# Counting edges for 64 targets by two source halves, each block's one-hots made by one tensor compare each

## The edit

Targets are counted in 20 windows of 64, each split by source halves of 625, so a window's 128 rows are (target, half) pairs and the moving one-hot has 625 columns. The three steps of a block are made by one compare for the target side (384 elements) and one for the source side (1875 elements), both of two tensors: a table of numbers, written by GpSimd, against the block's codes repeated along the free dimension. The one-hots are laid out with the three steps innermost, so TensorE reads them with a step of three elements. There are three sets of one-hots (the first block of a window always in the third) and two accumulators and output tiles. The preparation of the edge lists moves into the norm stage; every window is written out in the program, with a loop over the blocks behind its first one.

The diff, cut to its core (removed loops stand in the kernel above):

```diff
@@ -33,6 +33,13 @@
 EB = 375
 NEB = EDGES // EB
 SUB = EB // TOK
+STEPS = NEB * SUB
+WIN = 64
+SIDES = 2
+SIDE = N // SIDES
+NW = 20
+SETS = 3
+MID = SIDES * N // 2
 EPS = 1e-5
 FAR = 1.0e30
 MIX_HEADS, MIX_DIM = 8, 64
...
+class Edges:
+    def __init__(self, b, src, dst):
+        self.src, self.dst = src, dst
+        self.col = b.sb("g_col", [TOK, STEPS], F16)
+        self.code = b.sb("g_code", [TOK, STEPS], F16)
+        self.span_row = b.sb("g_span_row", [1, 2 * NW], I32)
...
+    def load(self, engine):
+        for w, edges in enumerate((self.src, self.dst)):
+            engine.dma_start(self.raw[:, w, :], edges.rearrange("(r e) -> r e", e=EB)).then_inc(self.loaded, 16)
+    def make_iotas(self, pool):
+        pool.iota(self.window[:, :], [[WIN - 1, 2]], base=0, channel_multiplier=WIN,
+                  allow_small_or_imprecise_dtypes=True).then_inc(self.iota_ready, 1)
+        pool.iota(self.block_no[:, :], [[1, NEB]], base=0, channel_multiplier=0,
+                  allow_small_or_imprecise_dtypes=True).then_inc(self.iota_ready, 1)
+    def make_codes(self, dve):
+        dve.wait_ge(self.loaded, 32)
+        self.link(dve, dve.tensor_copy(self.row[:, :, :], self.raw[:, :, :]))
+        dve.tensor_reduce(self.reach[:, 0:1], self.row[:, 1, :], AX.X, ALU.min).then_inc(self.reach_ready, 1)
+        dve.tensor_reduce(self.reach[:, 1:2], self.row[:, 1, :], AX.X, ALU.max).then_inc(self.reach_ready, 1)
+        self.link(dve, dve.tensor_scalar(self.upper[:, :], self.row[:, 0, :], float(SIDE), None, ALU.is_ge))
+        dve.scalar_tensor_tensor(self.code_row[:, 0, :], self.upper[:, :], -float(SIDE), self.row[:, 0, :],
+                                 ALU.mult, ALU.add).then_inc(self.code_ready, 1)
+        dve.scalar_tensor_tensor(self.code_row[:, 1, :], self.row[:, 1, :], float(SIDES), self.upper[:, :],
+                                 ALU.mult, ALU.add).then_inc(self.code_ready, 1)
+    def turn(self, pe, ident):
+        pe.wait_ge(self.reach_ready, 2)
+        for w in range(2):
+            ins = pe.matmul(self.reach_bank[0:NW, NEB * w:NEB * (w + 1)],
+                            self.reach[:, w:w + 1].to_broadcast([NEB, NW]), ident[0:NEB, 0:NEB],
+                            start=True, stop=True)
+        ins.then_inc(self.reach_spread, 1)
+        for w in range(2):
+            pe.wait_ge(self.code_ready, w + 1)
+            for k in range(SUB):
+                ins = pe.transpose(self.turn_bank[w][0:TOK, NEB * k:NEB * (k + 1)],
+                                   self.code_row[:, w, TOK * k:TOK * (k + 1)], ident[0:NEB, 0:NEB])
+            ins.then_inc(self.turned, 1)
...
+        dve.tensor_copy(self.span_int[:, :], self.span[:, :]).then_inc(self.span_ready, 1)
+        def by_step(bank):
+            return bank[0:TOK, 0:STEPS].rearrange("p (k r) -> p r k", k=SUB)
+        dve.wait_ge(self.turned, 2)
+        dve.tensor_copy(self.col[:, :].rearrange("p (r k) -> p r k", k=SUB), by_step(self.turn_bank[0]))
+        dve.tensor_scalar(self.code[:, :].rearrange("p (r k) -> p r k", k=SUB), by_step(self.turn_bank[1]), -float(MID), None,
+                          ALU.add)
+    def move_spans(self, sp):
+        sp.wait_ge(self.span_ready, 1)
+        sp.dma_start(self.span_row[0:1, :].rearrange("o (t k) -> o t k", k=2), self.span_int[:, :]
+                     ).then_inc(self.span_loaded, 16)
...
+            edges.move_spans(sp)
+            sp.wait_ge(edges.span_loaded, 16)
...
-            node_stats(dve, link, xrow, stats, mean_var, root_in, x_loaded).then_inc(var_ready, 1)
+            edges.make_codes(dve)
+            for t in range(4):
+                if t % 2 == 0:
+                    dve.wait_ge(x_loaded[t // 2], 16)
+                dve.bn_stats(stats[:, t, :], xrow[:, t, :])
+            edges.make_spans(dve)
+            node_stats(dve, link, xrow, stats, mean_var, root_in, x_loaded, 4).then_inc(var_ready, 1)
...
+            edges.load(act)
...
-def stage_count(nc, src, dst, ident, counts, fold_inputs, slots_in):
-
...
+    HALVES = (slice(0, 313), slice(313, SIDE))
+    PEEL = SETS - 1
...
-        src_hot = b.sb("c_src_hot", [TOK, SUB, NS], BF16)
-        dst_hot = b.sb("c_dst_hot", [TOK, SUB, TOK], BF16)
+        src_hot = b.sb("c_src_hot", [TOK, SETS, SIDE, SUB], BF16)
+        side_no = b.sb("c_side_no", [TOK, SIDE, SUB], F16)
+        dst_hot = b.sb("c_dst_hot", [TOK, SETS, P, SUB], BF16)
+        dst_no = b.sb("c_dst_no", [TOK, NW, P, SUB], F16)
-        count_out = b.sb("c_count_out", [TOK, NS], U16)
+        count_out = [b.sb(f"c_count_out{i}", [P, SIDE], U16) for i in range(2)]
-        acc = b.ps("c_acc", [P, NB, 512])
+        acc = [b.ps(f"c_acc{i}", [P, 2, 512]) for i in range(2)]
...
+        def span(engine, w):
+            first = engine.value_load(edges.span_row[0:1, 2 * w:2 * w + 1], min_val=0, max_val=NEB - 2)
+            stop = engine.value_load(edges.span_row[0:1, 2 * w + 1:2 * w + 2], min_val=2, max_val=NEB)
+            return first, stop
+        def windows(engine, start, block, end):
+            first, stop = span(engine, 0)
+            for w in range(NW):
+                start(w)
+                block(w, first, PEEL)
+                now, until = first + 1, stop
+                if w + 1 < NW:
+                    first, stop = span(engine, w + 1)
+                with engine.Fori(now, until) as r:
+                    block(w, r, r % 2)
+                end(w)
...
-            def store_counts(tiles):
-                with sp.Fori(tiles[0], tiles[-1] + 1) as t:
-                    sp.wait_ge(tile_copied, t + 2)
-                    sp.dma_start(counts[bass.ds(t * TOK, TOK), :], count_out[:, :]).then_inc(tile_stored, 16)
-
-            store_counts(range(NT))
-            sp.wait_ge(tile_stored, 16 * (NT + 1))
+            flat = counts.rearrange("n (s c) -> (n s) c", s=SIDES)
+            for w in range(NW):
+                sp.wait_ge(copied, w + 1)
+                sp.dma_start(flat[P * w:P * (w + 1), :], count_out[w % 2][:, :]).then_inc(stored[w % 2], 16)
+            for i in range(2):
+                sp.wait_ge(stored[i], 16 * NW // 2)
...
+            def numbers(w):
+                pool.iota(dst_no[:, w, :, :], [[1, P], [0, SUB]], base=P * w - MID, channel_multiplier=0,
+                          allow_small_or_imprecise_dtypes=True).then_inc(dst_no_ready, 1)
+            pool.iota(side_no[:, :, :], [[1, SIDE], [0, SUB]], base=0, channel_multiplier=0,
+                      allow_small_or_imprecise_dtypes=True).then_inc(dst_no_ready, 1)
+            numbers(0)
+            pool.memset(zeros[:, :], 0.0).then_inc(consts, 1)
+            for w in range(1, NW):
+                numbers(w)
+            pool.memset(zero_rows[:, :], 0.0).then_inc(consts, 1)
...
+            dve.reg_mov(serial, SUB)
+            dve.sem_inc(hot_used, 2 * SUB)
+            def start(w):
+                dve.wait_ge(dst_no_ready, w + 2)
+            def hot(w, r, ring):
+                at = ring if isinstance(ring, int) else bass.ds(ring, 1)
+                dve.wait_ge(hot_used, serial)
+                for to, number, code, n in ((dst_hot, dst_no[:, w, :, :], edges.code, P), (src_hot, side_no[:, :, :], edges.col, SIDE)):
+                    to = to[:, at, :, :]
+                    ins = dve.tensor_tensor(to if isinstance(ring, int) else to.rearrange("p o n k -> p (o n) k"), number,
+                                            code[:, bass.ds(r * SUB, SUB)].unsqueeze(1).to_broadcast([TOK, n, SUB]), ALU.is_equal)
+                ins.then_inc(hot_ready, 1)
+                dve.reg_add(serial, serial, SUB)
+            windows(dve, start, hot, lambda w: None)
...
+            for w in range(NW):
+                act.wait_ge(counted, w + 1)
+                if w >= 2:
+                    act.wait_ge(stored[w % 2], 16 * (w // 2))
+                for i, cols in enumerate(HALVES):
+                    ins = act.activation(count_out[w % 2][:, cols], acc[w % 2][:, i, 0:cols.stop - cols.start], ACT.Copy)
+                ins.then_inc(copied, 1)
...
+                    to, of = dst_hot[:, at, :, k], src_hot[:, at, :, k]
+                    if not isinstance(ring, int):
+                        to, of = to.rearrange("p o n -> p (o n)"), of.rearrange("p o n -> p (o n)")
+                    for i, cols in enumerate(HALVES):
+                        ins = pe.matmul(acc[w % 2][:, i, 0:cols.stop - cols.start], to, of[:, cols],
+                                        start=(ring == PEEL and k == 0) if isinstance(ring, int) else False, stop=False)
+                    ins.then_inc(hot_used, 1)
+            def end(w):
+                for i, cols in enumerate(HALVES):
+                    n = cols.stop - cols.start
+                    ins = pe.matmul(acc[w % 2][:, i, 0:n], zeros[:, 0:P], zeros[:, 0:n], start=False, stop=True)
+                ins.then_inc(counted, 1)
+            windows(pe, start, add, end)
...
@@ -2152,7 +2240,7 @@
 
 def gps_layer(nc, x, src, dst, gnn, mix, ffn, out):
```

(123 more changed lines are left out.)

55 lines of the change are left out of this document (3 added, 52 removed).

## What the kernel has to compute

```python
src = jnp.concatenate([_s, _d, _loop])      # 41250 edges, int32 in 0..1249
dst = jnp.concatenate([_d, _s, _loop])
_o = jnp.argsort(dst, stable=True)
src, dst = src[_o], dst[_o]
...
alpha = jnp.einsum('ehc,ehc->eh', q[dst], k[src]) / np.sqrt(OUT_DIM)
amax = jax.ops.segment_max(alpha, dst, num_segments=n)
ex = jnp.exp(alpha - amax[dst])
denom = jax.ops.segment_sum(ex, dst, num_segments=n)
attn = ex / denom[dst]
msg = attn[:, :, None] * v[src]
agg = jax.ops.segment_sum(msg, dst, num_segments=n).reshape(n, HC)
```

## The kernel as it stood

| | us |
|---|---|
| time, median of 3 (lowest to highest) | 2023.5 (2022.12 to 2023.55) |
| the profiled execution's own time | 2022.52 |
| its span in the profile | 2020.8 |
| count stage, first edge load issued | 232.73 |
| first source one-hot starts | 246.77 |
| last store of the counts issued | 495.93 |
| PE busy in the whole span | 1730.6 (86%) |
| DVE busy in the whole span | 1089.7 (54%) |

### One profiled run, no edit

The page is one execution under the profiler, slowest core; times in us unless marked ns, Lnnn a source line. Parts: engine busy times, 40 slices in busy tenths (PEclk is TensorE's granted clock), DMA queues, the critical chain, the costliest instruction groups (busy, mean ns, idle before and its releaser), DMA issues. The chain is left out here.

```text
span 2020.8 us, 27015 instructions
## 1 busy us (share of the span) xinstructions
PE 1730.6 (86%) x9318; PEld 1413.9 (70%) x9319; DVE 1089.7 (54%) x2321; ACT 460.6 (23%) x782; POOL 123.5 (6%) x133
## 2 busy tenths in 40 slices
PE   2889699997999989999999999999999504499983
PEld 2777445554788768898889889888999504388871
DVE  5425589997555335455544545455454534265645
ACT  1422100000333212122211222122121201255540
POOL 0000000000000004420000000000000001300005
PEclk8889799999899989999999999999999856699995
DMA  2100260000444233322111111121111162699975
GB/s 95 39 1 22 75 220 12 12 12 12 156 156 156 84 121 89 91 82 69 38 39 52 55 53 43 37 71 43 43 45 43 40 202 76 190 356 351 343 258 154
DMA packets 104616, 204.00 MB, mean 101 GB/s; under 512 B 10941, under 2 KB 11197, under 8 KB 104581
## 3 DMA queue, kind: packets, MB, share of 16 engines
q1 hardware_dynamic: 75053, 149.77, 22.2%
q10 hardware_dynamic: 18008, 35.29, 5.0%
q0 software_dynamic: 11520, 18.48, 3.4%
HBM read 153.51 MB, written 49.97 MB: 101 GB/s over the span
## 5 line engine op out<-in xcount | busy, mean ns | idle before, releaser
L366 PE MATMUL c_acc<-c_src_hot,c_dst_hot 125*125 125x418 bf16 x1071 | 222.2, 358 | 0.0
L317 DVE TENSOR_SCALAR c_src_hot<-c_node_no,c_edge_col 125x1254 bf16<-125x1254 f16 x357 | 193.7, 543 | 24.9 <-issue 24.1
L366 PEld LDWEIGHTS c_acc<-c_src_hot,c_dst_hot 125*125 125x125 bf16 x1071 | 119.1, 136 | 101.8 <-DVE c_dst_hot L319 85.2
L956 ACT ACTIVATE a_score<-a_score,a_shift 125x1254 f32<-125x1254 f32 x40 | 53.8, 1345 | 347.9 <-DVE a_shift L1034 347.9
L2055 PEld LDWEIGHTS e_mid_bank<-e_rows_t,e_weights 128*128 128x128 f32 x1024 | 120.6, 194 | 3.9 <-issue 0.6
L2055 PE MATMUL e_mid_bank<-e_rows_t,e_weights 128*128 128x98 f32 x1024 | 120.5, 277 | 0.0
L2002 DVE TENSOR_TENSOR e_down_lo<-e_weights,e_down_hi 128x512 fp32r<-128x512 f32 x128 | 79.9, 686 | 68.3 <-ACT e_down_hi L1960 68.2
L1106 PE MATMUL a_bank_c<-xnT_hi,a_query_w_hi 128*128 (+1 forms) x336 | 97.2, 289 | 8.6 <-DVE a_query_w_lo L1000 8.6
L1106 PE MATMUL a_bank_c<-xnT_lo,a_query_w_hi 128*128 (+1 forms) x336 | 95.2, 283 | 0.0
L1106 PE MATMUL a_bank_c<-xnT_hi,a_query_w_lo 128*128 (+1 forms) x336 | 94.9, 282 | 0.0
L319 DVE TENSOR_SCALAR c_dst_hot<-c_node_no,c_edge_col 125x125 bf16<-125x125 f16 x357 | 89.4, 251 | 0.0
(11 more groups left out here) (392 smaller groups left out, 3819.5 us busy)
## 6 DMA issues: line engine op xcount, KB each, us to landing
e_weights<-in_L_ffn_W SPq DMA_DIRECT2D x64, 1024.0 KB, 14.7
a_count<-counts_dram SPq DMA_DIRECT2D x40, 305.2 KB
a_hold<-hidden_dram ACTq DMA_DIRECT2D x20, 500.0 KB
hidden_dram<-a_hold ACTq DMA_DIRECT2D x20, 500.0 KB
slots_in_dram<-c_zero_rows SPq DMA_DIRECT2D x1, 6272.0 KB
e_rows<-slots_in_dram SPq DMA_DIRECT2D x32, 196.0 KB
slots_out_dram<-e_out ACTq DMA_DIRECT2D x32, 196.0 KB
query_fold<-query_fold_dram SPq DMA_DIRECT2D x5, 1024.0 KB
```

Of the source, the lines that this page charges most:

```text
L317: dve.tensor_scalar(src_hot[:, k, :], node_no[:, :], edge_col[:, 0, k, bass.ds(r, 1)], None, ALU.is_equal)
L366: ins = pe.matmul(acc[0:TOK, n, 0:BW], dst_hot[:, k, :], src_hot[:, k, BW * n:BW * (n + 1)], start=False, stop=False)
L956: act.activation(score[t][:, :], score[t][:, :], ACT.Exp, bias=shift[:, t:t + 1], scale=SCALE).then_inc(exp_done, 1)
```

## Forecast, written ahead of the run

VectorE was taken to bound the count stage: 246 us before, 197 after (187 for 129 blocks, 10 idle); with 11 gained and 3 lost by moving the setup, 57 us off gives 1966 us, range 1944 to 1998.

## On the chip

The kernel needs nearly the same time, 0.46% more.

| | before | after |
|---|---|---|
| time, median of 6 (lowest to highest), us | 2023.53 (2020.51 to 3032.56) | 2031.03 (2028.05 to 2035.37) |
| ratio to before, 95% interval | | 1.0046 (1.0032 to 1.0061) |
| the profiled execution, us | 2022.52 | 2035.37 |
| its span, us | 2020.8 | 2033.6 |
| granted clock of TensorE, mean of the span | 0.928 | 0.907 |

The change made the kernel slower by 0.46%, some 9 us. (One execution of before took 3032.56 us; the ratio leaves it out.) The stages lie as follows in the two profiled executions; the columns are start times in us.

The account below looks back on a forecast made before the run.

Parts of the forecast that it names:

- 1.45 was forecast: Count stage, one block on VectorE: 0.99 + 0.20 + 0.26 = 1.45 us, so 129 blocks take 187 us.
- a source compare as short as the forecast had assumed: Count stage, VectorE's compare of 1875 elements per block: 0.99 us, with fixed cost counted separately.
- 129 blocks of 375 edges in place of 119: Count stage: VectorE sets the pace; 20 windows make 110 + 19 = 129 blocks, 187 us.
- 0.53 ns an element for a compare of two 2-byte tensors: VectorE's one-hot compares: half the 4-byte cost of 1.05 ns an element, assumed because no row has it.
- fixed cost of 0.26 us a block: VectorE's two compares per block: 0.26 us beyond the element time, from 0.13 us fixed in a source one-hot.
- about 0.5 us idle per window: Count stage, window changes: second accumulator and early span loads leave about 0.5 us idle each, 10 us in all.
- TensorE's work to be hidden behind VectorE's: Count stage: TensorE's six products, at most 0.93 us a block, stay hidden while VectorE takes 1.45 us.
- six products of 313 columns at most 0.93 us: TensorE's work per block in the count stage, taken from 207 ns for 418 columns.
- the setup out of the stage: 14 us ahead of the first one-hot move into the norm stage: 11 us gained, about 3 lost by delaying x.
- a lower clock of TensorE: Count stage: at the lower level a block takes 1.6 us or more on TensorE; time about 1990 us.
- the compare at the 4-byte rate: Likeliest way to slower (chance of slower 0.11): compares over rows of three, 2.6 us a block, 340 us, about 2115 us.

## Looking back

### Why the prediction was wrong

The forecast was 1966 us, 57 us faster; the kernel became 0.46% slower (2031.03 against 2023.53). The main cause is that the count stage ran at the pace of a loop through both engines, which the forecast did not have: VectorE may run only two blocks ahead of TensorE, so compares, products and two hand-overs form a round trip of 3.88 us for two blocks, 1.94 a block where 1.45 was forecast. With three blocks allowed, and nothing else changed, a block took 1.71 us and the ratio to the kernel before fell from 1.0046 to 0.9906 (28 us). Two further terms were set too low. With the number tables taken off GpSimd's slow way of writing them the ratio fell to 0.9811 (19 us more), and with a source compare as short as the forecast had assumed (it left out the last 152 of each half's 625 sources) to 0.9687 (25 us more). That is 1960 us by the median before, and the forecast was 1966; its block took 1.48 us, the forecast's 1.45.

Point by point, in the profiled executions (12.8 us slower instead of 57 faster, 70 us to explain):

- The forecast had VectorE set the pace over 129 blocks of 375 edges in place of 119. The 129 blocks were right. Before the change VectorE did set it; after it, the loop through TensorE did.
- It took 0.53 ns an element for a compare of two 2-byte tensors. Wrong for this layout, and the first step that failed. The rate itself is right: compares of 1872 to 1875 elements in rows of 2, 4 or 6, or without rows, took 1.134 to 1.139 us. But in rows of three the same work took 1.455, because a row of odd length ends in a half-filled beat of two elements. So VectorE's block is 1.71 us instead of 1.45, 33 us over 129 blocks. These 33 us are a balance: by these lengths the rows of three cost 0.32 us in the source compare and some 0.07 in the target compare (64 beats at 1.0 ns, an estimate), together 0.39 us a block, and some 0.13 us of that was made up because the forecast's fixed cost of 0.26 us a block was too high. The Trainium skill has the two-element rate, in "Vector Engine (DVE) Microarchitecture Reference", section "5.1 Performance modes — why throughput varies by op and dtype". It also says there that with two sources a pair may span two rows of odd length. With one source repeated by a step of zero the compare in rows of three does not do so, and the measurement decides.
- It left about 0.5 us idle per window, 10 us in all, and took TensorE's work to be hidden behind VectorE's. This is the step that cost most. The span from the first compare to the last is 263.9 us, 43 more than 129 blocks of 1.71, where 10 were allowed. TensorE's work was shorter than VectorE's, as forecast, yet it was not hidden. At a depth of two it is hidden only if the round trip is shorter than two of VectorE's blocks (3.42 us), and it was 3.88. The sum compared engine with engine and left out the latency through both. Of the 43 us, 30 are the 0.23 us a block that the loop adds in its steady state (an estimate from 1.94 and 1.71).
- It gave six products of 313 columns at most 0.93 us. They took 1.44 us, or 6 x 0.21 = 1.28 from start to start, as the forecast counted them. The one-hots are read with a step of three elements; with the step taken away they took 1.05, or 6 x 0.15 = 0.9, so the forecast's figure holds for columns that lie side by side. The Trainium skill, "SBUF — State Buffer", section "Door 1: The DMA port swizzle (why `[64,N]` ≈ `[32,N]`)", gives for 2-byte types a step of up to 8 elements as free; at the full clock the step of three is not free here, by the measured 0.21 against 0.15 us a product. With the step taken away in the change itself (TensorE then reads other columns, and the counts are wrong) the kernel took 2019.88 us, 9 us less.
- It moved the setup out of the stage: 11 us gained, 3 lost. The move itself went well: the mix stage starts only 0.9 us later. But the tables that GpSimd writes with each number three times over took 9.0 and 1.9 us, and the first one-hot started only 2.1 us sooner than before. They also held back the zero rows and with them a 6.4 MB write, which then delayed the stores of the counts. That stall is part of the 43 us above: 5.6 us at its longest in the change, 14.7 us once counting was faster. With three blocks under way, the stage became 21 us shorter when both delays were gone.
- Clock. The forecast named a lower clock of TensorE as a way to 1990 us, at 1.6 us or more a block. The clock did fall: 0.74 to 0.87 in stretches of 50 us between 300 and 500 us, 1.00 before. It mattered through the loop: where it was at the lower level (0.50) six products took 1.77 instead of 1.44 us. With three blocks under way and no stall the clock between 300 and 400 us was 1.00 again, so most of the lower clock went with the waiting.
- The way to a slower kernel that it named (the compare at the 4-byte rate, 2.6 us a block, 2115 us) did not come; the compare ran at three quarters of the hoped rate (0.69 against 0.53 ns an element), not half. The kernel became slower by another way.

The sum: 33 (VectorE's block) + 33 (43 of loop, low clock and stall, less 10 allowed) + 6 (start at 244.6 instead of 238.8) - 3 (the last window is closed faster: fold starts 8.6 us behind the last compare, 11.3 before) is 69 of the 70 us. The loop, the clock and the stall were not separated further in the change itself.

### What to carry to other kernels

A consumer that is faster than its producer is not hidden by that alone: with d blocks allowed under way the pace is the larger of the producer's time and (producer + hand-over + consumer + hand-over) / d. Here two gave 3.88 / 2 = 1.94 us and three the producer's 1.71. What counts is how far the producer is allowed ahead, not the number of buffers: the change had three and allowed two blocks. Before packing several small compares into one, look at the innermost length that the repeated operand leaves and at the step that the reader gets: three was bad for both. When constants are made by a slow engine, ask also what stands behind them in its program.

### What the runs showed of the hardware

- A two-source 2-byte compare with one operand repeated in rows of n elements takes n / 2 beats, rounded up, of about 1.0 ns a row: 1.455, 1.134, 1.134 and 1.205 us for 1875 elements or a few less in rows of 3, 2, 4 (or 6) and 15.
- A product of 313 columns read with a step of 6 bytes starts 0.21 us after the one before it at the full clock, against 0.15 without the step. At the lower level (granted clock 0.50) the step costs nothing that shows: six products took 1.73 to 1.77 us with it and 1.73 to 1.75 without.
- GpSimd writes numbers with a repetition of three at 4.8 ns an element (9.0 us for 1875), without it at 0.93 (2.38 us for 2560).
- A one-source cast of 110x750 on VectorE, 0.55 us otherwise, took 18.82 us while GpSimd wrote tables one behind the other, and ended 0.4 us after the last of nine, whereas the two-source compares kept their 1.46 us beside such writes. The Trainium skill, "GPSIMD Engine Reference", section "1. Specifications", says that GpSimd's SBUF interfaces are shared with VectorE, with contention for VectorE's instructions in a two-port mode or with two SBUF inputs. The cast agrees with the first half, if it ran in such a mode, which no trace names; the compares do not show the second beside tables that GpSimd writes and that read nothing.
